# A two-layer graph network on one core: a second PSUM bank for v, the first three tiles turned by TensorE, a reordered start, and a last tile in halves

## The edit

- PSUM: v of tile t goes to `ps_t[1]` or `ps_s[2]` by the tile's parity, and the product of tile t waits for `v_lo_done` of tile t-2.
- Tiles 0 to 2 of layer 1: all 2048 columns are turned by TensorE, in four groups, each to a PSUM bank of its own, and ScalarE and VectorE split them from there. Their two DMA transposes and `inc_hi_tile` / `inc_lo_tile` are gone, and tiles 5 to 7 are loaded once the transposes of tiles 0 to 2 have read the ring's buffer.
- The orders of all engines up to step 4: ScalarE makes half of tile 1's mask, VectorE all of tile 2's; two of four parts of x's lo half move from VectorE to GpSimd; x's parts are awaited one by one; the weights are loaded before tile 2.
- From step 5 on, VectorE's step has `degree` and `xt_lo_tile` before `x1_tile`; the mask of tile n waits for the Sign of tile n-2 rather than that of n-1.
- The last tile of layer 2: exp, hi, lo, the transposes and the wait of the product go by halves of 1024 columns, and VectorE's `attend` of tile 13 comes behind both lo halves.

```diff
+    FIRST = 3
@@ v_bank
-            return ps_o[1] if t == NT - 1 else ps_t[1]
+            return ps_o[1] if t == NT - 1 else (ps_t[1], ps_s[2])[t % 2]
+        def rows(n):
+            return n + (1 - FIRST)
@@ sync: load_adj1, order of the start, last tile
-                if n >= RING:
-                    sp.wait_ge(row_lo_done, n - RING + 1)
-                    sp.wait_ge(last_lo_done, n - RING + 1)
+                if RING <= n < RING + FIRST:
+                    sp.wait_ge(first_trans_done, (n - RING + 1) * NG)
+                elif n >= RING:
+                    sp.wait_ge(row_lo_done, rows(n - RING))
+                    sp.wait_ge(last_lo_done, rows(n - RING))
...
+            def turn_last_prob(h):
+                hs, js = slice(h * HALF, (h + 1) * HALF), slice(h * NT // 2, (h + 1) * NT // 2)
+                sp.wait_ge(row_hi_part_done, h + 1)
+                sp.dma_start_transpose(t_hi[1][:, js, :], row_hi[1][:, hs]).then_inc(turned_hi_part[h], 16)
+                sp.wait_ge(row_lo_part_done, h + 1)
+                sp.dma_start_transpose(t_lo[1][:, js, :], row_lo[1][:, hs]).then_inc(turned_lo_part[h], 16)
...
-            for g in range(NG):
-                load_x(g)
-            load_adj1(2)
+            load_x(0)
+            load_x(1)
             sp.dma_start(bq_s[:, :], bq).then_inc(w_loaded, 16)
...
+            load_adj1(2)
+            load_x(2)
+            load_x(3)
             load_adj1(3)
-            turn_inc_hi(0)
-            turn_inc_lo(0)
+            load_adj1(4)
...
-            load_adj1(4)
-            turn_inc_hi(1)
-            for s in range(1, NT):
+            load_adj1(5)
+            load_adj1(6)
+            turn_inc_hi(FIRST)
+            for s in range(FIRST, NT):
                 turn_inc_lo(s)
-                if s - 1 + RING < NT:
-                    load_adj1(s - 1 + RING)
+                if s + 4 < NT:
+                    load_adj1(s + 4)
...
@@ tensor: turning, products, v, last tile
+            def first_transposes(n):
+                pe.wait_ge(inc_done, n + 1)
+                for g in range(NG):
+                    if n > 0:
+                        pe.wait_ge(first_lo_done, (n - 1) * NG + g + 1)
+                    transpose_group(n, g, ps_s[g]).then_inc(first_trans_done, 1)
...
-                    pe.wait_ge(v_lo_done, t)
+                    if t >= 2:
+                        pe.wait_ge(v_lo_done, t - 1)
...
-            inc_transposes(0)
-            inc_transposes(1)
+            first_transposes(0)
             weight_product()
             weight_biases()
+            first_transposes(1)
             for g in range(NG):
-                pe.wait_ge(x_lo_done, g + 1)
-            for s in range(2, NT + 2):
+                inc_product(0, g)
+            first_transposes(2)
+            for g in range(NG):
+                inc_product(1, g)
+            last_transposes(3)
+            for s in range(4, NT + 2):
                 inc_product(s - 2, 0)
...
-            for b in range(2):
-                prob_product(NT - 2 + b, b)
+            prob_product(NT - 2, 0)
+            pe.wait_ge(z_done, 2 * NT - 2)
+            for g in range(NG):
+                if g % 2 == 0:
+                    pe.wait_ge(turned_hi_part[g // 2], 16)
+                    pe.wait_ge(turned_lo_part[g // 2], 16)
+                product_group(1, 1, g, v_split)
@@ scalar: order of the start, last tile
+            def first_hi_tile(n):
+                for g in range(NG):
+                    act.wait_ge(first_trans_done, n * NG + g + 1)
+                    nc.scalar.copy(t_hi[n][:, g * LANES:(g + 1) * LANES, :],
+                                   ps_s[g][:, :]).then_inc(first_hi_done, 1)
...
+            second_mask_half()
             x_hi_part(0)
             x_hi_part(1)
-            inc_hi_tile(0)
+            first_hi_tile(0)
             x_hi_part(2)
             x_hi_part(3)
-            mask_tile(2)
-            layer1_step(0)
+            first_hi_tile(1)
+            mask_tile(3)
+            mask_tile(4)
+            first_hi_tile(2)
+            inc_hi_tile(3)
+            mask_tile(5)
...
-            layer1_step(1)
...
-            for s in range(2, NT + 2):
+            last_hi_group(3)
+            inc_hi_tile(4)
+            mask_tile(6)
+            last_hi_group(4)
+            xt_hi_tile(0)
+            mask_tile(7)
+            inc_hi_tile(5)
+            for s in range(5, NT + 2):
                 layer1_step(s)
...
-            for b in range(2):
-                layer2_step(NT - 2 + b, b, y=False)
+            layer2_step(NT - 2, 0, y=False)
...
+            last_exp(0)
+            act.wait_ge(turned_hi[1], turned_count(2 * NT - 3, 1))
+            last_hi(0)
+            last_exp(1)
+            last_hi(1)
@@ vector: one step of layer 1, order of the start, last tile
                 if s + 1 < NT:
                     inc_tile(s + 1)
-                if 0 <= s - 4:
-                    x1_tile(s - 4)
-                if s + 1 < NT:
                     degree(s + 1)
-                if 0 <= s - 5:
-                    xt_lo_tile(s - 5)
+                xt_lo_tile(s - 5)
+                x1_tile(s - 4)
...
-            first_mask(1, 1)
+            dve.wait_ge(mask_part_done, 3)
+            dve.wait_ge(half_mask_done, 1)
             first_count(1)
+            inc_tile(1)
+            degree(1)
+            first_lo_tile(0)
+            dve.wait_ge(adj_loaded[2], 16)
+            nc.vector.tensor_scalar(mask[0][:, :], adj_s[:, 2, :], 0.0, 0.0, ALU.is_gt, ALU.add,
+                                    accum_out=count[:, 0:1]).then_inc(count_done, 1)
             x_lo_part(0)
-            x_lo_part(1)
-            layer1_step(0)
+            inc_tile(2)
+            degree(2)
             x_lo_part(2)
-            x_lo_part(3)
-            layer1_step(1)
+            first_lo_tile(1)
+            inc_tile(3)
+            degree(3)
+            edge(0)
+            first_lo_tile(2)
+            weight_bias_tiles()
+            inc_lo_tile(3)
+            inc_tile(4)
+            degree(4)
+            weight_lo_tiles()
+            x1_tile(0)
+            edge(1)
+            inc_tile(5)
+            degree(5)
+            inc_lo_tile(4)
+            last_lo_group(3)
+            last_lo_group(4)
...
-            for s in range(2, NT + 2):
+            for s in range(5, NT + 2):
                 layer1_step(s)
...
+            dve.wait_ge(turned_lo[1], turned_count(2 * NT - 3, 1))
+            for h in range(2):
+                hs = slice(h * HALF, (h + 1) * HALF)
+                dve.wait_ge(row_hi_part_done, h + 1)
+                nc.vector.tensor_tensor(row_lo[1][:, hs], prob[1][:, hs], row_hi[1][:, hs],
+                                        ALU.subtract).then_inc(row_lo_part_done, 1)
...
             row_sum(NT - 1)
-            attend(NT - 3, 1)
-            prob_lo_tile(NT - 1, 1)
-            out_tile(NT - 3, 1)
-            for t in range(NT - 2, NT):
+            for t in range(NT - 3, NT):
                 attend(t, t % 2)
                 out_tile(t, t % 2)
```

More of the change, by code:

```diff
@@ L117, in gnn_layers @@
         den = sb("den", [P, 1])
+        den_parts = sb("den_parts", [P, 2])
         den_r = sb("den_r", [P, NT])
@@ L136, in gnn_layers @@
         x_hi_done = sem("x_hi_done")
-        x_lo_done = sem("x_lo_done")
+        x_lo_done = [sem(f"x_lo_done{i}") for i in range(NG)]
         bq_wide_done = sem("bq_wide_done")
@@ L146, in gnn_layers @@
         sign_done = sem("sign_done")
+        half_sign_done = sem("half_sign_done")
+        half_mask_done = sem("half_mask_done")
         mask_part_done = sem("mask_part_done")
@@ L152, in gnn_layers @@
         inc_done = sem("inc_done")
+        first_trans_done = sem("first_trans_done")
+        first_hi_done = sem("first_hi_done")
+        first_lo_done = sem("first_lo_done")
         trans_done = sem("trans_done")
@@ L184, in gnn_layers @@
         exp_done = sem("exp_done")
+        exp_part_done = sem("exp_part_done")
+        row_hi_part_done = sem("row_hi_part_done")
+        row_lo_part_done = sem("row_lo_part_done")
+        turned_hi_part = [sem(f"turned_hi_part{i}") for i in range(2)]
+        turned_lo_part = [sem(f"turned_lo_part{i}") for i in range(2)]
         den_r_done = sem("den_r_done")
@@ L210, in v_bank @@
         def v_bank(t):
-            return ps_o[1] if t == NT - 1 else ps_t[1]
+            return ps_o[1] if t == NT - 1 else (ps_t[1], ps_s[2])[t % 2]
+        def rows(n):
+            return n + (1 - FIRST)
         def turned_count(m, b):
-            return (m + 2 - b) * 8
+            return (m + (b - FIRST + 1)) * 8
         def wait_apart(eng, settled, *awaited):
@@ L249, in load_adj2 @@
                 if t < 2:
-                    sp.wait_ge(row_lo_done, NT + t - RING + 1)
-                    sp.wait_ge(last_lo_done, NT + t - RING + 1)
+                    sp.wait_ge(row_lo_done, rows(NT + t - RING))
```

(172 more changed lines are left out.)

17 lines of the change are left out of this document (removed).

## What the kernel has to compute

```python
# x: (2048, 256) f32, adj: (2048, 2048) f32, sparse, with a full diagonal
def layer0(cur, inc_m):
    head = (inc_m > 0).astype(inc_m.dtype)
    head = head / jnp.maximum(jnp.sqrt(jnp.sum(head * head, axis=-1, keepdims=True)), 1e-12)
    inc = inc_m + head
    return (inc @ cur) / jnp.sum(inc, axis=-1, keepdims=True)

def layer1(x, adj, Wq, bq, Wk, bk, Wv, bv):
    q, k, v = x @ Wq.T + bq, x @ Wk.T + bk, x @ Wv.T + bv
    a = q @ k.T / sqrt(256) + adj + adj
    return softmax(a, axis=-1) @ v

x = layernorm(x + layer0(x, adj))
x = layernorm(x + layer1(x, adj, Wq, bq, Wk, bk, Wv, bv))
```

## Where the time went without the edit

| what | before |
|---|---|
| time, median of 3 runs | 349.44 us (348.20 to 350.79) |
| the profiled execution: its own time | 349.22 us |
| the profiled execution: its span | 347.4 us |
| mean granted TensorE clock | 0.979 |
| busy: PE | 297.7 us (86%) |
| busy: VectorE (DVE) | 240.1 us (69%) |
| busy: ScalarE (ACT) | 181.0 us (52%) |
| busy: GpSimd (POOL) | 83.0 us (24%) |
| DMA, share of 16 engines' span | 80.6% |

### Profiler output for the unedited kernel

The page is one execution under the profiler, slowest core; times in us unless marked ns, Lnnn a source line. Parts: engine busy times, 40 slices in busy tenths (PEclk is TensorE's granted clock), DMA queues, the critical chain, the costliest instruction groups (busy, mean ns, idle before and its releaser), DMA issues.

```text
span 347.4 us, 6437 instructions
## 1 busy us (share of the span) xinstructions
PE 297.7 (86%) x2332; PEld 226.1 (65%) x2332; DVE 240.1 (69%) x516; ACT 181.0 (52%) x226; POOL 83.0 (24%) x92
## 2 busy tenths in 40 slices
PE   0178778788888888999989999999999999999964
PEld 0067667677777777898636666776666776666853
DVE  3959779877777779643656777767866667866631
ACT  1698888777888884232364444442244432244400
POOL 1225357644444443121100000000000000000120
PEclk9996989999999999999999999999999999999988
DMA  7999999999777844670069989999888899885460
GB/s 256 373 298 217 256 271 240 263 229 232 202 200 205 205 84 81 125 255 2 0 173 233 218 200 248 211 255 246 211 216 231 222 186 217 212 223 120 98 139 16
DMA packets 127319, 68.33 MB, mean 197 GB/s; under 512 B 117953, under 2 KB 122945, under 8 KB 123457
## 3 DMA queue, kind: packets, MB, share of 16 engines
q1 hardware_dynamic: 127296, 68.04, 80.6%
HBM read 36.57 MB, written 2.10 MB: 111 GB/s over the span
## 4 chain that ended last, share of the span: by engine, by line
issue 58%; PE 14%; ACT 8%; DMA 7%; DVE 7%; SPq 3%; POOL 2%; POOLq 0%; ACTq 0%; DVEq 0%
PE ps_o L412 9%; DMA adj_s<-in_adj 7%; ACT row_hi L566 4%; PE ps_t L454 3%; PE ps_s L461 2%; POOL rstd L341 2%; ACT mask L554 2%; ACT t_hi L573 2%; DVE row_lo L694 2%; DVE v_split L745 1%; SPq L238 1%; SPq L267 1%; ACT mask L557 1%; DVE adj_s L678 1%; DVE x_split L752 1%
## 5 line engine op out<-in xcount | busy, mean ns | idle before, releaser
L412 PE MATMUL ps_o<-x_split,t_hi 128*128 128x256 f16 x512 | 88.7, 279 | 6.9 <-DVE z L708 4.8
L341 POOL TENSOR_TENSOR rstd<-var_eps,minus_half 128x1 f32<-128x1 f32 x32 | 43.2, 1349 | 206.6 <-DVE var_eps L715 206.6
L412 PE MATMUL ps_o<-v_split,t_hi 128*128 128x256 f16 x512 | 86.3, 276 | 3.1 <-DMA t_lo<-row_lo 3.0
L641 ACT ACTIVATE adj_s<-adj_s,exp_bias 128x2048 f32<-128x2048 f32 x16 | 32.0, 2002 | 86.6 <-DVE exp_bias L834 86.6
L412 PE MATMUL ps_o<-x_split,t_lo 128*128 128x256 f16 x256 | 71.4, 279 | 0.0
L412 PE MATMUL ps_o<-v_split,t_lo 128*128 128x256 f16 x256 | 70.5, 275 | 0.0
L412 PEld LDWEIGHTS ps_o<-x_split,t_hi 128*128 128x128 f16 x512 | 50.5, 100 | 13.5 <-issue 5.1
L412 PEld LDWEIGHTS ps_o<-v_split,t_hi 128*128 128x128 f16 x512 | 50.5, 99 | 12.8 <-issue 3.9
L504 PE MATMUL ps_s<-xt_hi,yt_hi 128*128 128x512 f16 x128 | 48.5, 379 | 1.4 <-DVE chunk_max L822 1.4
L504 PE MATMUL ps_s<-xt_lo,yt_hi 128*128 128x512 f16 x128 | 48.5, 379 | 0.0
L504 PE MATMUL ps_s<-xt_hi,yt_lo 128*128 128x512 f16 x128 | 48.5, 379 | 0.0
(11 more groups left out here) (94 smaller groups left out, 380.8 us busy)
## 6 DMA issues: line engine op xcount, KB each, us to landing
adj_s<-in_adj SPq DMA_DIRECT2D x30, 1024.0 KB, 6.0
adj_s<-in_adj SPq DMA_DIRECT2D x4, 512.0 KB, 5.6
xs<-in_x SPq DMA_DIRECT2D x4, 512.0 KB, 9.3
out<-out_t SPq DMA_DIRECT2D x16, 128.0 KB, 2.7
t_hi<-row_hi SPq DMA_TRANSPOSE x32, 4.3
t_lo<-row_lo SPq DMA_TRANSPOSE x32, 4.3
wq_s<-in_wq SPq DMA_DIRECT2D x1, 256.0 KB, 8.5
wk_s<-in_wk SPq DMA_DIRECT2D x1, 256.0 KB, 8.4
```

Of the source, the lines that this page charges most:

```text
L341: nc.gpsimd.tensor_tensor(rstd[:, :], var_eps[:, :], minus_half[:, :], ALU.pow).then_inc(rstd_done, 1)
L412: last = nc.tensor.matmul(ps_o[p][:, 0:D], left[:, j, :], right[:, j, c:c + D], start=(j == 0 and a == 0), stop=(j == NT - 1 and a == 2))
L641: nc.scalar.activation(prob[b], score, ACT.Exp, scale=2.0, bias=exp_bias[:, :], accum_out=den[:, :]).then_inc(exp_done, 1)
```

## Forecast, written ahead of the run

It took layer 1 as bound by a loop through four engines, with DMA saturated at the start, and layer 2 by PE. 349.4 - 8 - 3 - 4 = 334.4, stated as 335 us, range 329 to 342.

## On the chip

Change in run time: -6.7%.

The kernel after takes 325.28 us (median of 4 runs, 325.04 to 326.95), beside 348.88 us before on the same chip (4 runs there; 349.44 was the median of the first three): ratio 0.933, 95% interval 0.928 to 0.938, so 6.7% faster, 23.6 us by the medians. The range of 329 to 342 us does not hold it.

A forecast was written before the change was run, and what follows sets the result against it.

The forecast's parts named there:

- the second bank for v: Layer 1: removes PE's wait for VectorE to read v; step 7.8 to 8.2 us, about 8 us over nine steps.
- the new start: Start: fewer DMA transposes, earlier loads, tile 0's product some 2 us sooner; of 4.8 + 2 us, 3 counted.
- the last tile in halves: End of layer 2: all is turned about when the product before ends; 4 us in all.
- four resources: Layer 1 step, 80 to 100 us: PE 7.5 us busy, ScalarE 7.3, VectorE 6.9, DMA 7.6; some gain expected back.
- The DMA share of 0.84: Layer 1: DMA engines busy 7.6 us of a step of about 9.0 us; could hold later steps near 9 us.
- PE's 7.5 us of busy time in a step: Layer 1, 80 to 100 us: PE's busy time in a step of about 9.0 us.
- PE's wait of 4.8 us for z: Start, 40 to 50 us: one PE wait, counted with 2 us of earlier product toward the 3 us gain.
- 3.0 for the wait and 1.5 for the clock less 0.5 for the pieces: Last tile: PE's wait for the lo half, matmuls at half clock, and the cost of halves; 4 us in all.
- The way to be slower that it named: VectorE's new start order delays product and v 6 to 8 us, DMA holds steps near 9 us: about 352 us; slower by over 1%: 0.02.

## Afterwards

### Why the prediction was too small

The prediction forecast 335 us: 8 us less from the second bank for v, 3 from the new start, 4 from the last tile in halves. The direction and the three places were right; the size of the largest was not.

**The main cause of the measured gain is the second PSUM bank for v**, together with the order of VectorE's step that lets it work fully. Put into the kernel before, the bank alone took it from 349.3 to 336.0 us (13.3 us); taken out of the kernel after, the time rose from 325.3 to 339.6 us (14.3 us). With the bank and the new order of VectorE's step it was 333.6 us beside 350.0: 16.4 us, the largest part of the 23.6 us measured. The mechanism is the one that the prediction named: PE waited 14.9 us, in ten waits, until VectorE had read v, and with two banks it waits for the read of two tiles ago, which has long been done. What was wrong was the size.

**The step that failed: "As four resources then stand within half a microsecond of one another, I expect some of it back, and a step of 7.8 to 8.2 us: over the nine steps that had the wait, about 8 us."** Hardly anything of the wait came back: the step became 7.53 us with the bank alone and 7.22 us in the middle of layer 1 after. The step before less its wait, 9.04 - 1.65 = 7.39 us, would have been the better forecast; that is the whole 14.9 us of the waits, of which the prediction took back about 7. Three readings were at fault.

- The DMA share of 0.84, 7.6 us of a 9.04 us step, was read as work that sets a floor. In 80 to 100 us the share is 1.05 after, with tiles going by every 7.22 us and no wait of PE for a transfer. A share of time that packets took is not a need that the transfers have; it had also been over 1 before, in 20 to 30 us. The Trainium skill says of the bottleneck that for DMA the occupancy misleads, since there are 16 engines ("Perfetto Trace Analysis", section "Identifying the Most-Contended Engine"). The trace agrees, with 0.84 before and 1.05 after.
- PE's 7.5 us of busy time in a step was read as its need. It comes from 20 us of the profile, which is not a whole number of steps; in one step, from 94.98 to 104.02 us, PE is busy 7.39 us. Its work laid end to end is 7.23 us, and the trace before shows that too: v's first product is at 94.98 us, and x1's two blocks, 0.22 us where nothing holds them, begin at 101.99.

```profile
94.98 0.27 PE L454 MATMUL ps_t<-wv_hi,xt_hi 128*128 128x258 f16 x1 [1.65 <-DVE v_split L745]
...
101.99 0.38 PE L435 MATMUL ps_t<-ident,x_t 128*128 128x128 f32 x2
...
104.02 0.27 PE L454 MATMUL ps_t<-wv_hi,xt_hi 128*128 128x258 f16 x1 [1.65 <-DVE v_split L745]
```

  The other 0.16 us is the profile's modelled end of the last matmul ahead of the wait: these two blocks count 0.38 us here.
- Near-equal loads on four engines were expected to cost waiting. After, VectorE and ScalarE are busy 19.5 and 19.5 of 20 us and PE 20.0: the loads overlapped almost fully. That two banks leave nearly no wait in a loop through all engines is my reading of it; no run tests it apart.

The gain is also not spread as the waits are. Without the second bank the kernel after has only two short waits behind z of tile 10, of 0.30 us each, and yet 3.3 of the 14.0 us by which the kernel after leads this copy at z of tile 15 arise there.

**VectorE's new order (xt_lo before x1) was left out of the sum.** The prediction gave it no term. While PE waits for v it is worth nothing in the step, which is 9.04 us with one bank in either order; once PE does not wait it is worth 2.5 us by the medians (3.5 by the ratios to the kernel before, which was timed on two occasions): the bank alone left PE 0.12 us idle a step and x1's blocks at 0.41 us where they need 0.22, because VectorE stood for rstd ahead of a read that PE was waiting for. With the bank and this order the time was 333.6 us, with the bank alone 336.0.

**The start: predicted 3 us, measured 4.9 us alone (4.1 of them in layer 1) and 3.9 us on top of bank and order.** PE's wait of 4.8 us for z is gone, as the prediction said, and it was right that much of the lead comes back; but both were larger than it thought. The product of tile 0 begins 4.2 us earlier (22.75 us, before 26.97) and not 2, z of tile 0 begins 13.2 us earlier, and z of tile 2 only 4.7 us. That the net came near 3 is in part luck. In 30 to 40 us VectorE is busy 9.8 of 10 us and ScalarE 9.9 while the DMA share is 0.31, so in that stretch the limit is more likely these two than DMA; the parts of the new start were not tried one by one. A second brake is GpSimd's queue, seen in the timeline of the kernel after:

```profile
45.22 0.19 ACT L632 ACTIVATION_READ_ACCUMULATOR mask<-mask 128x1 f32 x1
...
45.64 2.51 POOL L415 TENSOR_TENSOR wv_lo<-wv_u,wv_hi 128x516 f16<-128x516 f32 x1
48.11 0.73 POOL L380 TENSOR_TENSOR xs<-x_t,bv_s 128x256 f32<-128x256 f32 x1
48.81 0.22 POOL L365 TENSOR_SCALAR head_r<-count 128x1 f32<-128x1 f32 x1
...
49.72 2.35 DVE L796 SCALAR_TENSOR_TENSOR adj_s<-mask,head_r,adj_s 128x2048 f32<-128x2048 bf16 x1 [1.40 <-POOL head_r L368]
...
52.98 0.44 PE L495 MATMUL ps_t<-ident,x_t 128*128 128x128 f32 x2 [3.17 <-DVE x_t L845]
```

Tile 6 is counted at 45.4 us, but its norm is computed only at 48.8, behind `wv_lo` and a kept x1; VectorE stands 1.4 us, x1 of tile 1 is late behind it, and PE stands 3.17 us, its longest wait after the first tile. GpSimd's queue can explain at most 1.4 of these; the rest is VectorE's own list ahead of x1. No run moved `wv_lo`, so this is read from the trace and not shown by an experiment.

**The last tile: predicted 4 us; 4.4 us measured when it was undone (3.0 by the ratios to the kernel before), 2.3 us when it was done alone.** By the traces the part from the last z of layer 1 to the end is 4.4 us shorter when the halves are put in and 4.9 us longer when they are taken out. From before to after, the wait went from 3.0 to 0.5 us, and the last product, from its first matmul to z, from 7.2 us (with a stretch at half clock) to 5.5; so the prediction's terms, 3.0 for the wait and 1.5 for the clock less 0.5 for the pieces, were about right. Done alone, 2.2 us were lost again by z of tile 4 of layer 1, with a lower granted clock there, for a reason that stays open.

**Measured, the sum** is 16.4 us (bank and order), 3.9 us (start) and 4.4 us (last tile), 24.7 us. These terms are the steps from the kernel before over two kernels between to the kernel after, so they add up by construction and do not check one another; they differ from the 23.6 us measured by the 1.1 us between the times of the kernel before on the two occasions. The prediction's own terms added up to 15. The way to be slower that it named, with DMA holding the steps near 9 us, rested on the same misread share.

### What to carry to other kernels

When one wait recurs in every step and a second buffer takes it away, take as the new step the old step less that wait, and look whether the longest engine's work, laid end to end over exactly one step, is shorter still. A DMA share is no floor for it. Then look at what was hidden behind the wait: in a queue that runs in order, put the read that frees a buffer ahead of the operation that waits for another engine. The Trainium skill advises to rotate independent matmul groups through different PSUM banks ("Perfetto Trace Analysis", section "Matmuls"); here the trace agrees, at 13.3 us for one more bank. And work that only brings the first tiles forward keeps only as much of its lead as the next bound lets through, here 4.7 of 13.2 us.

### What the runs showed of the hardware

- TensorE's granted clock after much the same wait was not always the same. Ahead of the last tile's product, in the kernel before and in the kernel after with the last tile undivided, PE stood 3.0 and 3.4 us for the lo half, and the clock then read 0.50 (1.2 GHz) over 2 us:

```profile
337.00:339.00 2.00, 2.00 (x11) 1.39 (x10) 0.00 (x0) 0.00 (x0) 0.00 (x0) 0.50 0.03 8
```

  With the new start alone put into the kernel before, PE stood 3.4 us at the same place, behind the same work, and the clock stayed at full level:

```profile
332.00:334.00 2.00, 2.00 (x21) 1.79 (x20) 0.00 (x0) 0.00 (x0) 0.00 (x0) 1.00 0.03 10
334.00:336.00 2.00, 2.00 (x21) 1.80 (x19) 0.00 (x0) 0.00 (x0) 0.00 (x0) 1.00 0.00 0
```

- From the first matmul of the last tile's product to its z it took 5.5 us in the kernel without the dip and in the kernel after, and 7.2 and 7.1 us in the two with it: the dip costs 1.6 to 1.7 us, on top of the wait. A dip is thus a cost that a pause may or may not bring.
- A profile's DMA share can stand over 1 for 20 us (1.05, and 1.12 with bank and order in the kernel before) while no transfer is late for PE.
